# Swapping two PSUM banks and splitting one projection in a pipelined three-layer kernel

## What was changed

The use of the normalised rows of layer 0 (turned by TensorE, read by ScalarE and VectorE) moves from bank m to bank k, and the router's places product (rank) from bank k to bank m. The order of the instructions stays as it is there. The projection of the next image's queries, one call behind the turning of the layer-1 maxima, becomes two: the first half ahead of that turning, the second behind it. The first pass keeps its own call with both halves.

```diff
@@ def _plan():
     PLAN.append(("k", "k", HEAD))
     PLAN.append(("m", "v", HEAD))
-    PLAN.append(("m", "norm", 0))
-    PLAN.append(("k", "rank", 2))
+    PLAN.append(("k", "norm", 0))
+    PLAN.append(("m", "rank", 2))
@@ ScalarE
-                    act.wait_ge(filled["m"], ps_.use("m", "norm", 0) + 1)
-                    nc.scalar.activation(in_hi[:], ps["m"][:].rearrange("p (k t) -> p k t", k=2), ACT.Copy).then_inc(s_in_hi, 1)
+                    act.wait_ge(filled["k"], ps_.use("k", "norm", 0) + 1)
+                    nc.scalar.activation(in_hi[:], ps["k"][:].rearrange("p (k t) -> p k t", k=2), ACT.Copy).then_inc(s_in_hi, 1)
@@ TensorE
+                def half_0(bk, w, c):
+
+                    if c == 0:
+                        take(bk, bk, HEAD)
+                    mm = project_0(ps[bk][0:CP, c * HW:(c + 1) * HW], w[:, :, c * CP:(c + 1) * CP])
+                    if c == KC - 1:
+                        mm.then_inc(filled[bk], 1)
+
                 def queries_or_keys_0(bk, w):
 
-                    take(bk, bk, HEAD)
-                    for c in range(KC):
-                        mm = project_0(ps[bk][0:CP, c * HW:(c + 1) * HW], w[:, :, c * CP:(c + 1) * CP])
-                    mm.then_inc(filled[bk], 1)
+                    half_0(bk, w, 0)
+                    half_0(bk, w, 1)
@@ TensorE, before the layer-1 projections
-                    pe.wait_ge(freed["m"], ps_.before["m"])
+                    pe.wait_ge(freed["k"], ps_.before["k"])
@@ TensorE
+                if HEAD in on and not ps_.first:
+                    pe.wait_ge(s_w[0], 16 * 5)
+                    pe.wait_ge(s_in0, batch[HEAD] + 1)
+                    half_0("q", w_q0, 0)
                 if 1 in on:
                     shifts(1)
                 if HEAD in on and not ps_.first:
-                    pe.wait_ge(s_w[0], 16 * 5)
-                    pe.wait_ge(s_in0, batch[HEAD] + 1)
-                    queries_or_keys_0("q", w_q0)
+                    half_0("q", w_q0, 1)
@@ TensorE
-                    turned("m", "norm", normed[0], 0, P)
+                    turned("k", "norm", normed[0], 0, P)
                 if 2 in on:
-                    take("k", "rank", 2)
+                    take("m", "rank", 2)
...
@@ VectorE, router_places
-                    wait_filled("k", "rank", 2)
+                    wait_filled("m", "rank", 2)
...
@@ VectorE
-                    two_chunks = ps["m"][:].rearrange("p (k t) -> p k t", k=2)
+                    two_chunks = ps["k"][:].rearrange("p (k t) -> p k t", k=2)
                     dve.wait_ge(s_in_hi, batch[0] + 1)
...
                     nc.vector.tensor_tensor(in_lo[:], two_chunks[:, 0, :], in_hi[:, 0, :],
-                                            ALU.subtract).then_inc(freed["m"], 1)
+                                            ALU.subtract).then_inc(freed["k"], 1)
```

More of the change, by code:

```diff
@@ L1136, in run @@
                     pe.wait_ge(s_norm[0], batch[0] + 1)
-                    turned("m", "norm", normed[0], 0, P)
+                    turned("k", "norm", normed[0], 0, P)
                 if 2 in on:
-                    take("k", "rank", 2)
+                    take("m", "rank", 2)
                     pe.wait_ge(s_taken, batch[2] + 1)
                     for t in range(BT):
-                        at = ps["k"][:, t * E:(t + 1) * E]
+                        at = ps["m"][:, t * E:(t + 1) * E]
                         nc.tensor.matmul(at, ones_b[:], before_b[:], start=True, stop=False, skip_group_check=True)
@@ L1148, in run @@
                                               skip_group_check=True)
-                    mm.then_inc(filled["k"], 1)
+                    mm.then_inc(filled["m"], 1)
                 if 1 in on:
@@ L1472, in router_places @@
                 def router_places():
-                    wait_filled("k", "rank", 2)
-                    nc.vector.tensor_tensor(place[:], ps["k"][:, 0:BT * E].rearrange("p (t e) -> p t e", t=BT),
-                                            list_start[:, None, :].to_broadcast([P, BT, E]), ALU.add).then_inc(freed["k"], 1)
-                    dve.wait_ge(freed["k"], ps_.use("k", "rank", 2) + 1)
+                    wait_filled("m", "rank", 2)
+                    nc.vector.tensor_tensor(place[:], ps["m"][:, 0:BT * E].rearrange("p (t e) -> p t e", t=BT),
+                                            list_start[:, None, :].to_broadcast([P, BT, E]), ALU.add).then_inc(freed["m"], 1)
+                    dve.wait_ge(freed["m"], ps_.use("m", "rank", 2) + 1)
                     chain(nc.vector.tensor_tensor(place_of[:], taken[:], place[:, :, None, :].to_broadcast([P, BT, TOPK, E]),
```

## The program it belongs to

```python
x = x + _L0_conv_ref(_gn(x), Wq, Wk, Wv, Wo_w, Wo_b, rel_pos_bias, rel_coords)
t = _to_tokens(x)
t = t + _L1_attn_ref(_ln_t(t), W_qkv, W_out, b_out)   # softmax(q k^T * SCALE) v, 12 heads
t = t + _L1_ffn_ref(_ln_t(t), gate_w, gate_bank, up_bank, down_bank)  # top 2 of 8 experts
x = _from_tokens(t, x)
```

## The kernel as it stood

| what | before |
|---|---|
| time, median of 3 runs | 532.23 us (529.93 to 534.2) |
| profiled execution: time | 531.46 us |
| profiled execution: span | 529.6 us |
| mean granted TensorE clock | 0.909 of full speed |
| TensorE (PE) busy | 441.7 us, 83% |
| VectorE (DVE) busy | 354.8 us, 67% |
| ScalarE (ACT) busy | 184.2 us, 35% |
| GpSimd (POOL) busy | 175.5 us, 33% |

### Its profile

The page is one execution under the profiler, slowest core; times in us unless marked ns, Lnnn a source line. Parts: engine busy times, 40 slices in busy tenths (PEclk is TensorE's granted clock), DMA queues, the critical chain, the costliest instruction groups (busy, mean ns, idle before and its releaser), DMA issues.

```text
span 529.6 us, 13624 instructions
## 1 busy us (share of the span) xinstructions
PE 441.7 (83%) x4739; PEld 353.6 (67%) x4739; DVE 354.8 (67%) x958; ACT 184.2 (35%) x392; POOL 175.5 (33%) x158
## 2 busy tenths in 40 slices
PE   4977898998989989999999796640399999999980
PEld 2845666776667667667766574330299999999970
DVE  6776686798888888888888676674055555555540
ACT  4241335244262262443532515810033333333320
POOL 5533001003012022040030220303257777777852
PEclk9998899999999999999999775655599999999995
DMA  7963000000100100000001220010123444444431
GB/s 187 381 218 131 1 2 2 16 22 2 35 0 0 35 0 15 20 0 15 20 2 36 107 90 20 3 35 1 41 41 67 71 71 71 71 71 71 71 50 15
DMA packets 20134, 27.87 MB, mean 53 GB/s; under 512 B 5594, under 2 KB 16314, under 8 KB 19970
## 3 DMA queue, kind: packets, MB, share of 16 engines
q0 software_dynamic: 8560, 9.12, 10.5%
q1 hardware_dynamic: 11106, 15.89, 9.1%
q10 hardware_dynamic: 432, 2.36, 1.2%
HBM read 19.46 MB, written 7.90 MB: 52 GB/s over the span
## 4 chain that ended last, share of the span: by engine, by line
PE 68%; DVE 10%; ACT 7%; issue 6%; DMA 5%; POOL 1%; SPq 0%; POOLq 0%; DVEq 0%; ACTq 0%
PE bank L1192 12%; PE bank L1208 7%; PE bank L863 6%; PE bank L850 6%; PE bank L1037 5%; ACT soft L571 5%; PE bank L923 3%; PE bank L1015 3%; PE bank L937 3%; DVE top L1491 3%; PE bank L955 3%; PE bank L892 3%; PE bank L1201 2%; DMA out<-soft 2%; PE bank L1009 2%
## 5 line engine op out<-in xcount | busy, mean ns | idle before, releaser
L721 POOL TENSOR_TENSOR ln_rstd<-ln_var,half 128x2 f32<-128x2 f32 x16 | 11.3, 709 | 198.6 <-DVE ln_var L1407 190.8
L1491 DVE TENSOR_REDUCE top<-bank 128x2 f32<-128x512 f32 x96 | 61.0, 684 | 14.8 <-PE bank L923 14.7
L762 POOL DMA_INDIRECT out<-soft x39 | 61.6, 1580 | 26.3 <-SPq L495 16.5
L1192 PE MATMUL bank<-arena,tile_lo 128*128 x156 | 61.9, 398 | 1.2 <-DVE tile_lo L1638 1.2
L571 ACT ACTIVATE soft<-bank 128x512 f32<-128x512 f32 x96 | 49.6, 602 | 28.5 <-PE bank L943 28.5
L1638 DVE TENSOR_TENSOR tile_lo<-bank,tile_hi 128x256 fp32r<-128x256 f32 x40 | 17.0, 425 | 61.2 <-ACT tile_hi L658 61.2
L1192 PE MATMUL bank<-arena,tile_hi 128*128 x156 | 53.4, 342 | 0.0
L739 POOL DMA_INDIRECT lists<-entry,place_u x32 | 32.8, 1025 | 62.0 <-DVE place_u L1481 54.7
L755 POOL DMA_INDIRECT soft<-rows,soft x40 | 39.4, 984 | 29.0 <-DVE soft L1632 11.4
L668 ACT ACTIVATE soft<-bank 128x384 f32<-128x384 f32 x39 | 19.2, 492 | 85.2 <-PE bank L1201 85.2
L1208 PE MATMUL bank<-w_d,soft 128*128 x234 | 45.7, 331 | 0.7 <-ACT soft L668 0.7
(11 more groups left out here) (187 smaller groups left out, 934.6 us busy)
## 6 DMA issues: line engine op xcount, KB each, us to landing
w_gu<-in_w_gu SPq DMA_DIRECT2D x5, 768.0 KB, 13.3
w_d<-in_w_d SPq DMA_DIRECT2D x8, 288.0 KB, 4.8
w_gu<-in_w_gu ACTq DMA_DIRECT2D x3, 768.0 KB, 5.9
xt<-in_xt SPq DMA_DIRECT2D x1, 1536.0 KB, 13.1
out<-xt SPq DMA_DIRECT2D x8, 192.0 KB, 2.0
rows<-normed SPq DMA_DIRECT2D x8, 192.0 KB, 2.0
w_gu<-in_xc SPq DMA_DIRECT2D x1, 1344.0 KB, 10.3
w_d<-in_w SPq DMA_DIRECT2D x1, 960.0 KB, 14.1
```

The lines of the kernel that those rows point to most:

```text
L762: nc.gpsimd.indirect_dma_start(out, bass.IndirectOffsetOnAxis(ap=row_u[:, j:j + 1], axis=0), y[:, j % 2, :], None, compute_op=ALU.add).the ...
L1192: mm = nc.tensor.matmul(bank[2 * g + s][:, 0:HID], x[:, s, k * P:(k + 1) * P], w.rearrange("p a n -> p (a n)"), start=(n == 0), stop=(n == ...
L1491: nc.vector.tensor_reduce(top[1][:, :, j], ps[r][:].rearrange("p (t m) -> p t m", t=BT), AX.X, ALU.max).then_inc(freed[r], 1)
```

## On the chip

The kernel now needs 1.1% more time.

| what | before | after |
|---|---|---|
| time, median | 532.23 us (529.93 to 534.2) | 540.38 us (534.75 to 546.65) |
| ratio to before | | 1.0114, 95% interval 1.0073 to 1.0155 |
| profiled execution: time | 531.46 us | 534.75 us |
| profiled execution: span | 529.6 us | 532.9 us |

The change made the kernel slower by 1.1%.

What follows compares the result with a forecast made beforehand. The prediction took TensorE and VectorE to bound the looped passes by turns. It summed -0.5 (looped passes), -1.5 (pass 1) and +1.7 (pass 0) to -0.3 us: 531.9 us, range 527 to 535.

Steps and rivals of the forecast that it cites:

- the wait moves and is not won: Looped passes: waits of 0.51 and 1.03 us filled, but TensorE then waits for taken_b; of 1.5 us about 0.1 kept.
- a wait that moves was priced at nothing: Looped passes, ahead of the router's places product: TensorE comes early and waits for VectorE instead, with no cost counted.
- -0.5 us for the looped passes: Five looped passes: about 0.1 us kept in each, 0.5 us in all.
- pass 0: Window scores at the next pass's head wait for VectorE's last read of the keys' bank: 1.7 us lost.
- Pass 1: No router there: its wait of 1.1 us goes, and with the split about 1.5 us is kept.
- The way to faster that was named: VectorE's chain also moves up, six passes keep 1.5 us: about 523.5 us; faster by over 1% had chance 0.12.

Runs made afterwards that it cites:

- TensorE's wait broken in two: Changed kernel, but TensorE waits for the values' bank to be emptied ahead of the normalised rows' transposes, not behind them; median 541.36 us, ratio 1.0155.

## Review

### Why the prediction was wrong

Forecast were 531.9 us, in a range from 527 to 535, against 532.23 us before; measured were 540.38.

**The main cause.** The changed kernel is 1.1% slower because it gathers TensorE's idle time in each looped pass at one place, just ahead of layer 1's weighted sum (the 48 matmuls of its attention weights with the values), and in some passes TensorE's granted clock then falls from 2.4 to 1.2 GHz during that sum. The 48 matmuls took 4.36 us and not 2.80, and three of the five looped passes of the profiled execution took 37.8 to 37.9 us and not 36.15: 5.1 us. With the transposes of the normalised rows issued three times, so that eight more of them fill 0.9 us of the wait, no looped pass of the profiled execution was slow and the kernel took 532.69 us, against 532.23 before and 540.38 with the change (ratio to the kernel before 0.9992, against 1.0114). More work on the engine, less time. The executions without a trace agree. By their mean granted clock and span, the changed kernel spent an estimated 109 us at the lower clock, the kernel before 93, and the one with the wait filled 97. The 16 us more can cost up to 8 us, as much as the medians differ by. The Trainium skill, TensorE: Matmul & The Clock Gate, Part 1, says that the gate sets the clock by how busy TensorE has been recently, and passes either half or all of the pulses; this trace agrees, with the granted clock at 1.00 ahead of the weighted sum, at 0.50 within it, and the fall behind the pass's longest wait, 1.90 us.

**Right: the wait moves and is not won.** The prediction said that the choice of experts, taken_b, which VectorE makes, would hold TensorE, so that of the 1.5 us of filled waits about 0.1 us is kept. taken_b came at 194.41 us and not at 194.32, TensorE waited 1.90 us for it, and the looped passes in which the clock stayed up took 36.15 and 36.18 us against 36.18 and 36.22: about 0.04 us kept. VectorE was not quite without a gap ahead of taken_b, as the prediction had it (it waits 0.18 us for GpSimd), but nothing came earlier by that.

**The step that failed: a wait that moves was priced at nothing.** The sum took "TensorE comes early and waits for VectorE instead" as neutral. The order of events is neutral; the clock behind it is not. Before, 0.51 us of waiting lay at the turning of the maxima, 12 us ahead of the other wait, the 1.03 us before the transposes. With the change 1.9 to 2.0 us lie in one place. The split of the queries' projection puts most of it there: alone, with the banks as before, it left up to 1.32 and 0.47 us there, the clock fell in two of the five weighted sums, and the kernel took 541.7 us in the median, with a ratio of 1.0113. The swapped banks alone left 1.35 to 1.39 us there, no looped pass of the profiled execution was slow, and the kernel took 536.59 us in the median, with a ratio of 1.0047. The sum had -0.5 us for the looped passes; it was +5.0 us in the traces, and no way to a slower kernel was named.

**Mis-sized: pass 0.** Predicted were 1.7 us, because the window scores must wait until VectorE has read the normalised rows out of the keys' bank. That wait is 1.67 us, as said. But the way from pass 0 to pass 1 grew by 3.8 us: the clock fell behind this wait too, and the 20 layer-1 projections took 3.90 us and not 2.63. The rest, about 0.4 us ahead of pass 0's weighted sum and 0.4 us in layer 0's output projection (2.90 us and not 2.48), comes from falls of the clock in a stretch that the change does not touch. With the window scores waiting only for the keys, and no more, this way shrank from 32.25 to 28.85 us; the median was 538.56 us, too near to size the gain by it.

**Pass 1: the mechanism was right, the size came out larger.** Predicted were 1.5 us won, measured 2.8. In the kernel before the clock fell once in that pass, at 61.6 us, and in the changed kernel it did not. The kernel with the split alone, which also had no such fall, took 34.07 us there, so the swapped banks are worth 1.0 us, near the 1.1 us of the wait that went; the one with the banks alone took 33.32 us, so the split is worth 0.3 us. Together that is 1.3 us, near the forecast, and the rest is the clock, which the change was not expected to spare: luck.

**The way to faster that was named** was that VectorE's chain would move up too and all 1.5 us be kept. It did not: the looped passes with the clock up differ by less than 0.1 us.

**What stays open.** Not every long wait is followed by a fall: in the changed kernel a wait of 2.00 us at 158 us was not, one of 1.90 us at 194 us was. With TensorE's wait broken in two, pass 0 had one of 2.74 us, and none followed. So the length of a wait alone does not tell whether the clock falls, and what else does stays open; that idle time close together counts is what fits the traces, one of each kernel, and no more. The executions of the changed kernel lie from 534.75 to 546.65 us, against 529.93 to 534.2 before. The slowest has the lowest mean clock, 0.888 against 0.905 in the profiled one, so more slow passes are likely there but were not seen. But the one of 539.85 us has 0.905 too, so its 5 us more are hardly the clock's. The same holds for the kernel with the banks alone, 536.59 us in the median: one execution of 537.12 us had a mean clock of 0.912, the profiled one, of 531.24 us, 0.911. Two traces, of the split alone and of the wait broken, show a wait of VectorE, of 2.63 and 3.10 us, for a releaser that the profile calls remote, a loss of such a kind; what it is was not found.

### What to carry to other kernels

Where another engine's chain sets the time, as VectorE's does here up to taken_b, filling TensorE's waits does not shorten the pass, it only moves the idle time to the next semaphore; ask where it will lie and how much idle time already lies there, since TensorE's clock can fall behind it, as it did here, and slow work that does set the time. When a tuned stretch gets slower with the same instructions, compare the length of an unchanged group of matmuls (here 2.80 against 4.36 us) and the granted clock behind the longest wait before looking for a new dependency. And when a buffer changes its last reader, look for every wait that counts all its uses, in the passes at the edge of the pipeline as well as in the loop.

### What the runs showed of the hardware that was not expected

- The clock fell to half behind waits of 1.90 to 1.99 us, in passes in which TensorE had hardly another wait (in the pass before, with the clock up, it was busy 33.8 of 36.2 us): the weighted sum took 4.36 us and not 2.80. Waits of 1.03 to 1.39 us at that place had no fall behind them in the looped passes of any of four profiled executions.
- Two waits of 1.36 and 0.30 us, with four transposes between them, had falls behind them as one of 1.90 us did: the median was 541.36 us against 540.38.
- The same length of wait had a fall behind it or none: 2.00 us none, 1.90 us one, in the same execution; and one of 2.74 us in another none.
- Eight more transposes in each looped pass, whose result is not needed (the twelve took 1.47 us, the four 0.60), lowered the median by 7.7 us, to 532.69 us.
